# Building the attention operand in quarters of a head, with GpSimd sharing the products

**Trace summary.** One profiled execution on the slowest core, in us unless ns is written; L12 is line 12 of the kernel. 1 busy time (PEld: TensorE's weight loads), 2 busy tenths in 40 slices (PEclk: granted clock), 3 DMA queues, 4 the chain that ended last, 5 costly groups with the idle time before them and its releaser, 6 DMA issues.

```text
span 715.8 us, 22925 instructions
## 1 busy us (share of the span) xinstructions
PE 618.3 (86%) x9998; PEld 535.4 (75%) x9998; DVE 574.6 (80%) x1043; ACT 517.0 (72%) x479; POOL 122.7 (17%) x150
## 2 busy tenths in 40 slices
PE   0899999999999962999898898997998998999750
PEld 0776666666666642999898898996998987999750
DVE  5884676564664546888999989999989999989988
ACT  1783655555465337999799897998997998997431
POOL 0000010100100110130221212212202302202474
PEclk9999999999999975899999999999999999999985
DMA  7883799998988022673892793866757927938622
GB/s 232 319 298 128 285 383 359 380 349 339 362 308 360 22 76 78 125 151 96 157 205 66 139 208 67 170 154 115 139 136 136 170 83 150 188 89 168 128 87 91
DMA packets 33632, 134.13 MB, mean 187 GB/s; under 512 B 3712, under 2 KB 12800, under 8 KB 24064
## 3 DMA queue, kind: packets, MB, share of 16 engines
q0 software_dynamic: 12672, 46.14, 34.3%
q1 hardware_dynamic: 20000, 86.19, 31.9%
q10 hardware_dynamic: 864, 0.36, 0.2%
HBM read 82.28 MB, written 4.26 MB: 121 GB/s over the span
## 4 chain that ended last, share of the span: by engine, by line
PE 46%; DVE 42%; ACT 5%; issue 4%; DMA 1%; SPq 0%; DVEq 0%; ACTq 0%
PE ps L1340 23%; PE ps L1417 16%; DVE arena_a L1032 9%; DVE arena_a L1023 6%; DVE arena_b L1053 4%; DVE arena_b L1032 4%; PE ps L1298 4%; DVE arena_a L1041 3%; ACT arena_a L684 3%; PE ps L1282 2%; DMA arena_b<-in_x_dram 1%; DVE arena_b L1041 1%; DVE arena_b L1023 1%; DVE arena_b L385 1%; DVE cent_hT L1200 1%
## 5 line engine op out<-in xcount | busy, mean ns | idle before, releaser
L1417 PE MATMUL ps<-arena_b,arena_a 128*128 128x99 bf16 x6144 | 293.7, 209 | 31.1 <-DVE arena_a L1032 25.7
L1417 PEld LDWEIGHTS ps<-arena_b,arena_a 128*128 128x128 fp8e4 x6144 | 282.0, 98 | 37.7 <-issue 17.0
L684 ACT ACTIVATE arena_a<-arena_a,nsj 128x2048 int8<-128x2048 f32 x136 | 263.1, 1994 | 20.3 <-PE ps L1417 19.1
L1340 PE MATMUL ps<-arena_b,adjT 128*128 128x388 bf16 x1024 | 174.4, 327 | 1.5 <-DVE arena_b L834 1.5
L1340 PEld LDWEIGHTS ps<-arena_b,adjT 128*128 128x128 fp8e4 x1024 | 99.0, 97 | 67.8 <-issue 1.8
L1032 DVE TENSOR_TENSOR arena_a<-arena_a,adjT 128x1024 uint32<-128x1024 uint32 x96 | 116.1, 1219 | 15.6 <-ACT arena_a L684 9.8
L570 ACT ACTIVATE adjT<-ps 128x1024 uint16<-128x1024 uint16 x64 | 62.4, 1020 | 84.4 <-PE ps L1298 84.3
L1417 PE MATMUL ps<-arena_b 128*128 128x99 bf16 x2048 | 101.7, 209 | 10.5 <-DVE arena_b L1032 10.2
L536 POOL DMA_DIRECT2D arena_a<-adjT x72 | 64.9, 901 | 261.1 <-PE ps L1417 261.1
L1417 PEld LDWEIGHTS ps<-arena_b 128*128 128x128 fp8e4 x2048 | 95.1, 98 | 11.7 <-issue 5.9
L684 ACT ACTIVATE arena_b<-arena_a,nsj 128x2048 int8<-128x2048 f32 x48 | 93.3, 1995 | 0.2
(11 more groups left out here) (161 smaller groups left out, 464.5 us busy)
## 6 DMA issues: line engine op xcount, KB each, us to landing
arena_a<-in_adj_dram SPq DMA_DIRECT2D x64, 1024.0 KB, 6.9
arena_a<-adjT POOLq DMA_DIRECT2D x72, 512.0 KB, 6.0
arena_a<-si_rows SPq DMA_DIRECT2D x8, 1024.0 KB, 6.9
arena_b<-adjT POOLq DMA_DIRECT2D x16, 512.0 KB, 5.0
arena_b<-in_x_dram SPq DMA_DIRECT2D x4, 512.0 KB, 7.2
arena_b<-in_x_dram SPq DMA_DIRECT2D x16, 128.0 KB, 5.2
x_rows<-arena_b SPq DMA_DIRECT2D x16, 128.0 KB, 2.3
arena_a<-x_rows SPq DMA_DIRECT2D x2, 1024.0 KB, 6.9
```

The source lines that it names most:

```text
L684: last = nc.scalar.activation(unit_i8[slot(u)][:, :, p], srow[g], ACT.Sign, scale=-1.0, bias=nsj[:, h, jj * 4 + 2 * k + p:jj * 4 + 2 * k + ...
L1340: last = nc.tensor.matmul(ps_l0[s % 2][B % 2], adj_f8[:, J // 2, B * P:(B + 1) * P, J % 2], v0[:, J, :], start=(J == 0), stop=(J == NB - 1))
L1417: return nc.tensor.matmul(ps_acc[:, n // 2, at:at + W1], unit_f8[slot(u)][:, n * P:(n + 1) * P, p], v1[:, group].rearrange("q s c -> q (s ...
```

**Starting point.**

- time, median of three runs: 717.03 us (715.88 to 718.68)
- time of the profiled execution: 717.72 us
- span of its trace: 715.8 us
- PE / DVE / ACT / POOL busy: 618.3 / 574.6 / 517.0 / 122.7 us
- chain that ended last: PE 46%, DVE 42%, ACT 5%, issue 4%
- matmuls of the second layer, L1417: x6144 from arena_b and arena_a, x2048 from arena_b
- 460 to 480 us, inside a pass: PE busy 20.00 us, 453 matmuls; DVE 19.51; ACT 20.00
- 480 to 500 us, a joint of two passes: PE 16.80, 349 matmuls; DVE 19.65; ACT 17.88
- 380 to 400 us, the same joint one head earlier: PE 16.48, 342 matmuls; DVE 19.65; ACT 17.42
- 420 to 440 us: PE 18.76, 422 matmuls; DVE 16.96; ACT 18.66
- adding DMAs arena_a<-adjT: 901 ns to issue, median 6.0 us from issue to landing
- joint near 484 us: sums from 484.02 us, 3.90 us; GpSimd's next DMA issue at 489.00 us

**Task.**

```python
def _L1_gnn_ref(x, adj, W, a, gamma, beta):
    ...
    h = (x @ W).reshape(N, H, D)
    a1, a2 = (a[:D, 0], a[D:, 0])
    si = jnp.einsum('nhd,d->nh', h, a1)
    sj = jnp.einsum('nhd,d->nh', h, a2)
    e = si[:, :, None] + sj.T[None, :, :]
    e = jnp.where(e > 0, e, ALPHA * e)
    mask = adj[:, None, :] > 0
    e = jnp.where(mask, e, NEG_INF)
    attn = jax.nn.softmax(e, axis=-1)
    out = jnp.einsum('nhm,mhd->nhd', attn, h).reshape(N, H * D)
    mu = out.mean(axis=-1, keepdims=True)
    var = out.var(axis=-1, keepdims=True)
    return gamma * (out - mu) * jax.lax.rsqrt(var + LN_EPS) + beta
...
h = jnp.maximum(_layernorm(x, axis=-1), 0.0)
x = x + _L0_gnn_ref(h, adj, ...)
h = jnp.maximum(_layernorm(x, axis=-1), 0.0)
x = x + _L1_gnn_ref(h, adj, ...)
```

**Modification.** The operand is built in four quarters of eight node blocks instead of eight chunks of four, with two product buffers instead of four. In heads 1 to 3 the products of quarters 0 to 2 move from VectorE to GpSimd, which starts them once the first bank of a joint is read; quarter 3's stays on VectorE. The lone rows' product (`fin_lone`) moves to GpSimd in all eight passes. `fin_near` and `fin_far` are joined into `fin_factors`. Unit 13 is no longer flipped by VectorE but by an adding DMA. Unit 10's second comparison moves from ScalarE to VectorE. In head 0 quarter 0 is made wholly on VectorE, in two halves. The places of the casts and subtractions in the lists of ScalarE and VectorE are set by new tables. Left out of the diff below: the two product buffers, the buffer of the lone rows (`lone_rows`, over constants that are no longer used by then), the sizes `QB` = 8 and `NQ` = 4, and new semaphores.

```diff
@@ -266,6 +265,8 @@
         v1_made = sem("v1_made")
+        v1_half = sem("v1_half")
+        lone_made = sem("lone_made")
         v1_prod = sem("v1_prod")
@@ -290,10 +291,10 @@
         DVE_Q = (1, 2, 3)
-        DVE_UNITS = (1, 3, 5, 7, 9, 11, 12, 13, 15)
+        DVE_UNITS = (1, 3, 5, 7, 9, 10, 11, 12, 13, 15)
         DVE_CMPS = len(DVE_UNITS)
-        FLIPPED = (1, 3, 13, 14, 15)
-        FIN_STEPS = 7
+        FLIPPED = (1, 3, 14, 15)
+        FIN_STEPS = 5
         OG = 4
@@ -335,10 +336,20 @@
-        V1_STARTS = {c - 4: (0, c) for c in range(5, NCH)}
+        V1_PRODUCTS = {0: (0, 2), 2: (0, 3)}
+        V1_HIGHS = {1: (0, 1), 2: (0, 2), 4: (0, 3)}
+        V1_RESTS = {1: (0, 1), 2: (0, 2), 4: (0, 3)}
+        V1_MIDDLES = {2: (0, 1), 3: (0, 2), 5: (0, 3)}
+        V1_LOWS = {2: (0, 1), 3: (0, 2), 5: (0, 3)}
+        EARLY_MIDDLES = [2]
         for h in range(1, HEADS):
-            for c in range(NCH):
-                V1_STARTS[(2 * h - 1) * PAIRS + 2 + c] = (h, c)
+            at = (2 * h - 1) * PAIRS
+            V1_HIGHS.update({at + 5: (h, 0), at + 7: (h, 1), at + 9: (h, 2), at + 11: (h, 3)})
+            V1_RESTS.update({at + 5: (h, 0), at + 7: (h, 1), at + 10: (h, 2), at + 11: (h, 3)})
+            V1_MIDDLES.update({at + 6: (h, 0), at + 9: (h, 1), at + 11: (h, 2), at + 12: (h, 3)})
+            V1_LOWS.update({at + 6: (h, 0), at + 9: (h, 1), at + 11: (h, 2), at + 12: (h, 3)})
+            EARLY_MIDDLES += [at + 9, at + 11]
+            V1_PRODUCTS[at + 10] = (h, 3)
@@ -353,47 +364,45 @@
-        def v1_chunk(h, c):
-
-            js = slice(c * CH, (c + 1) * CH)
-            prod4 = prods[(h * NCH + c) % PRODS]
-            dst = v1[:, c * 2 * CH:(c + 1) * 2 * CH]
-            return prod4, prod4.rearrange("p j b c -> p (j b) c"), dst, js
-
-        def v1_product(dve, h, c):
-            prod4, _, _, js = v1_chunk(h, c)
-            m = h * NCH + c
-            if m >= PRODS:
-                dve.wait_ge(v1_made, m - PRODS + 1)
-            elif m == PRODS - 1:
-                dve.wait_ge(exps_made, 4)
+        def v1_quarter(q, js=slice(0, QB)):
+
+            prod4 = prods[q % 2][:, js]
+            dst = v1[:, 2 * (q * QB + js.start):2 * (q * QB + js.stop)]
+            return prod4, prod4.rearrange("p j b c -> p (j b) c"), dst
+
+        def v1_product(eng, waiter, h, q):
+            prod4, _, _ = v1_quarter(q)
+            js = slice(q * QB, (q + 1) * QB)
+            if h * NQ + q >= 2:
+                waiter.wait_ge(v1_made, h * NQ + q - 1)
+            waiter.wait_ge(exps_made, 4 if q else 2)
             bd_h = bd[:, h, js, :]
-            nc.vector.tensor_copy(prod4[:, :, :, DH], bd_h)
+            eng.tensor_copy(prod4[:, :, :, DH], bd_h)
             rows = hx[:, js, h * DH:(h + 1) * DH]
-            nc.vector.tensor_tensor(prod4[:, :, :, 0:DH], rows.unsqueeze(2).to_broadcast([P, CH, 2, DH]),
-                                    bd_h.unsqueeze(3).to_broadcast([P, CH, 2, DH]), ALU.mult)\
+            eng.tensor_tensor(prod4[:, :, :, 0:DH], rows.unsqueeze(2).to_broadcast([P, QB, 2, DH]),
+                              bd_h.unsqueeze(3).to_broadcast([P, QB, 2, DH]), ALU.mult)\
                 .then_inc(v1_prod, 1)
-        def v1_first_rest(dve, h, c):
-            _, prod, dst, _ = v1_chunk(h, c)
-            dve.wait_ge(v1_hi, h * NCH + c + 1)
+        def v1_first_rest(dve, h, q):
+            _, prod, dst = v1_quarter(q)
+            dve.wait_ge(v1_hi, h * NQ + q)
             nc.vector.tensor_tensor(prod, prod, dst[:, :, 0, :], ALU.subtract).then_inc(v1_rest, 1)
-        def v1_low(dve, h, c):
-            _, prod, dst, _ = v1_chunk(h, c)
-            dve.wait_ge(v1_mid, h * NCH + c + 1)
+        def v1_low(dve, h, q):
+            _, prod, dst = v1_quarter(q)
+            dve.wait_ge(v1_mid, h * NQ + q)
             nc.vector.tensor_tensor(dst[:, :, 2, :], prod, dst[:, :, 1, :], ALU.subtract).then_inc(v1_made, 1)
-        def v1_high(act, h, c):
-            _, prod, dst, _ = v1_chunk(h, c)
-            act.wait_ge(v1_prod, h * NCH + c + 1)
+        def v1_high(act, h, q):
+            _, prod, dst = v1_quarter(q)
+            act.wait_ge(v1_prod, h * NQ + q + 1)
             if h > 0:
-                act.wait_ge(rest_used, (h - 1) * (2 * NU) + NU + (c + 1) * (CH // 2) + 2)
+                act.wait_ge(rest_used, (h - 1) * (2 * NU) + NU + (q + 1) * (QB // 2) + 2)
             nc.scalar.activation(dst[:, :, 0, :], prod, ACT.Copy).then_inc(v1_hi, 1)
-        def v1_middle(act, h, c):
-            _, prod, dst, _ = v1_chunk(h, c)
-            act.wait_ge(v1_rest, h * NCH + c + 1)
+        def v1_middle(act, h, q):
+            _, prod, dst = v1_quarter(q)
+            act.wait_ge(v1_rest, h * NQ + q)
             nc.scalar.activation(dst[:, :, 1, :], prod, ACT.Copy).then_inc(v1_mid, 1)
@@ -472,7 +481,7 @@
-            sp.wait_ge(v1_made, HEADS * NCH)
+            sp.wait_ge(v1_made, HEADS * NQ)
             for to, vector in ((gam, gamma), (bet, beta)):
@@ -530,11 +539,34 @@
-            for u in added:
-                h, g, n = u // (2 * NU), u // NU % 2, u % NU
+            def add_adjacency(h, g, n):
+                u = (2 * h + g) * NU + n
                 pool.wait_ge(q_used, u + 3)
...
                                accum_op=ALU.add).then_inc(rest_in[slot(u)], 16)
+
+            def summing(h, g):
+                pool.wait_ge(bank_read, (2 * h + g + 1) * BANKS + 1)
+
+            def rows_for_lone(h, g):
+                if h + g > 0:
+                    pool.wait_ge(head_out, 2 * h + g)
+                nc.gpsimd.tensor_tensor(lone_rows, lone[:, g * GB:(g + 1) * GB].unsqueeze(2).to_broadcast([P, GB, DH]),
+                                        hsum1[:, h:h + 1, 0:DH].to_broadcast([P, GB, DH]), ALU.mult)\
+                    .then_inc(lone_made, 1)
+
+            for h in range(HEADS):
+                for g in range(2):
+                    for n in range(NU):
+                        if n not in FLIPPED:
+                            add_adjacency(h, g, n)
+                    summing(h, g)
+                    if g == 0 and h < HEADS - 1:
+                        v1_product(nc.gpsimd, pool, h + 1, 0)
+                        v1_product(nc.gpsimd, pool, h + 1, 1)
+                    if g == 1 and h < HEADS - 1:
+                        v1_product(nc.gpsimd, pool, h + 1, 2)
+                    rows_for_lone(h, g)
@@ -700,13 +732,7 @@
             for k, t_k in enumerate((t_b, t_c)):
                 nc.scalar.activation(ac[:, :, k, :], t_k, ACT.Exp).then_inc(exps_made, 1)
-            for c in range(1, 4):
-                v1_high(act, 0, c)
             compare_unit(0, 0, 0, 1)
-            for c in range(1, 4):
-                v1_middle(act, 0, c)
-            v1_high(act, 0, 4)
-            v1_middle(act, 0, 4)
@@ -716,12 +742,14 @@
                             compare_unit(h, g, jj, 0)
-                        if at - 4 in V1_STARTS:
-                            v1_middle(act, *V1_STARTS[at - 4])
+                        if at in EARLY_MIDDLES:
+                            v1_middle(act, *V1_MIDDLES[at])
                         if at > 0:
                             compare_unit(h, g, jj, 1)
-                        if at - 2 in V1_STARTS:
-                            v1_high(act, *V1_STARTS[at - 2])
+                        if at in V1_MIDDLES and at not in EARLY_MIDDLES:
+                            v1_middle(act, *V1_MIDDLES[at])
+                        if at in V1_HIGHS:
+                            v1_high(act, *V1_HIGHS[at])
@@ -1061,59 +1089,57 @@
             def fin_done(w, n):
...
-            def fin_near(h, g):
+            def fin_factors(h, g):
                 dve.wait_ge(bank_read, (2 * h + g + 2) * BANKS)
                 dve.wait_ge(exps_made, 4)
-                nc.vector.tensor_tensor(near, near, ac[:, h, 0, g * GB:(g + 1) * GB].unsqueeze(2)
-                                        .to_broadcast([P, GB, C1]), ALU.mult).then_inc(fin_steps, 1)
-
-            def fin_far(h, g):
-                nc.vector.tensor_tensor(far, far, ac[:, h, 1, g * GB:(g + 1) * GB].unsqueeze(2)
-                                        .to_broadcast([P, GB, C1]), ALU.mult).then_inc(fin_steps, 1)
+                factors = ac[:, h, :, g * GB:(g + 1) * GB].rearrange("p k n -> p n k")
+                nc.vector.tensor_tensor(res, res, factors.unsqueeze(3).to_broadcast([P, GB, 2, C1]), ALU.mult)\
+                    .then_inc(fin_steps, 1)
             def fin_both(h, g):
+                fin_done(2 * h + g, 1)
+                nc.vector.tensor_tensor(near, near, far, ALU.add).then_inc(fin_steps, 1)
+
+            def fin_den(h, g):
                 fin_done(2 * h + g, 2)
-                nc.vector.tensor_tensor(near, near, far, ALU.add).then_inc(fin_steps, 1)
-
-            def fin_den(h, g):
-                fin_done(2 * h + g, 3)
                 nc.vector.scalar_tensor_tensor(out=head_den, in0=lone[:, g * GB:(g + 1) * GB], scalar=float(N),
...
```

(160 more changed lines are left out.)

**Estimate beforehand.** VectorE's backlog at pass joints was taken as the bound, TensorE's rate as the cap. Of some 20 us saved, 12 us plus 0.5 us from the last pass, less 0.5 to 1 us for the first quarter, gave 705.5 us (697 to 714).

**Outcome.** Run time went up by 2.8%.

The changed kernel took 737.04 us (median of four runs, 733.5 to 740.52) against 716.62 us before: a ratio of 1.028, 95% interval 1.022 to 1.0339. It is slower by about 20 us, where 705.5 us was forecast.

The account below looks back on a forecast made before the run.

Parts of the forecast that it names:

- VectorE's backlog at the joints of passes: Second layer's eight passes: VectorE's backlog after the sums sets the price, busy 19.65 of 20 us; TensorE's rate caps the gain.
- 2.7 us per pass off VectorE: Per pass: lone rows' product 0.69 us, quarter products 1.8 us, joined factors and longer instructions 0.3 us; some 20 us in all.
- the strongest way to the other side: Late in each pass: unit 13's adding DMA may land after TensorE wants it; slower overall had chance 0.09.
- the landing time: Unit 13's adding DMA: 0.9 us of issue and 6.0 us to landing, against five units, 7.0 us, before TensorE wants it.
- an unfavourable case: Unit 13's addition, with GpSimd's products delaying unit 0's: 2 us late twice a pass would give 725 us.
- The gain that was forecast: Whole kernel: 12 us reaching the end and 0.5 us from the last pass, less 0.5 to 1 us for the first quarter.
- loss from the new first quarter: Head 0: splitting the first quarter into halves may cost 0.5 to 1 us.
- the 1.5 us that the prediction let reach the end: Per pass: of about 2.7 us saved on VectorE, 1.5 us reach the end, as VectorE already has slack elsewhere; 12 us.
- GpSimd's share: At a joint: about 4.7 us of GpSimd work, 1.45 us per 512 elements, fitting in 4 to 5 us of idle time.
- unit 0's first: After a joint: GpSimd's products delay unit 0's adding DMA; part of the 2 us late twice a pass, 725 us.
- taking a flip (1.22 us) from VectorE pays for the tenth comparison: VectorE, each pass: one comparison more, 1.28 us, and one flip less, 1.22 us, come out even.

**Why the prediction was wrong.**

The prediction said: VectorE's backlog at the joints of passes sets the price; the change takes 2.7 us per pass off VectorE, of which 12 us in all reach the end; 705.5 us. As the strongest way to the other side it named the adding DMA of unit 13 (the transfer of adjacency that turns a unit's near weights into far weights), and gave "slower" a chance of 0.09.

**The main cause.** The change gives the turn of unit 13, of the sixteen units of a pass, to a DMA of 512 KB issued by GpSimd. In all eight passes that DMA landed 9.7 to 11.0 us after its issue, because SyncE issued a 1,024 KB load within 1.9 us of it, and TensorE's waits for such DMAs rose from 2.5 to 28.4 us. With this one unit turned by VectorE again and everything else of the change kept, the kernel took 707.9 us instead of 737.0 us. With unit 13 left to the DMA and only the 1,024 KB loads started after it, it took 708.5 us. Both ways the whole loss was gone. With nothing but unit 13's DMA put into the kernel before, it took 730.5 us against 717.9 us.

**The step that failed: the landing time.** The prediction set 0.9 us of issue and a landing of 6.0 us against a deadline of 7.0 us, five units of 1.41 us. The deadline was about right: in the fourth pass TensorE came to a stop 6.8 us after the issue. The 6.0 us was the median of 72 transfers, most of which ran with no 1,024 KB load beside them; unit 13's took 10.9 us there. The median was the wrong statistic for a transfer with a fixed place in the pass. What shares that place could be read in the trace of the kernel before, at the end of its fourth pass (timeline of GpSimd's and SyncE's issues):

```profile
467.34 0.86 POOL L536 DMA_DIRECT2D arena_a<-adjT  x1 [1.98 <-PE ps L1417]
470.20 0.86 POOL L536 DMA_DIRECT2D arena_a<-adjT  x1 [2.00 <-PE ps L1417]
472.89 0.33 SPq L453 DMA_DIRECT2D arena_a<-si_rows  x1
```

Adding DMAs go out 2.9 us apart. The next place in the row, 473.1 us, is unit 13's, and the row load stands 0.2 us ahead of it. That load starts when the pass's comparisons are done, which is about when the late units are multiplied, so in the changed kernel the two met in all eight passes. In the pass above unit 12's DMA, the last one before the change, had 2.7 us of lead on the load and landed in 6.0 us. But the lead was not always so long. In the third pass:

```profile
421.41 0.86 POOL L536 DMA_DIRECT2D arena_a<-adjT  x1 [1.99 <-PE ps L1417]
...
422.25 0.34 SPq L453 DMA_DIRECT2D arena_a<-si_rows  x1
...
430.86 3.03 PE L1417 MATMUL ps<-arena_b,arena_a 128*128 128x99 bf16 x64 [1.24 <-DMA arena_a<-adjT]
```

```profile
arena_a<-adjT POOLq DMA_DIRECT2D x1, 512.0 KB, 9.4
```

Here the lead is 0.84 us, the landing takes 9.4 us, and TensorE waits 1.2 us for it. In the first, third, fifth and seventh pass of the kernel before, unit 12's DMA was 0.7 to 0.9 us ahead of the load and landed in 8.1 to 9.4 us. So the collision and its size stood in the trace before the change, at little cost there: 2.5 us of waits for adding DMAs in all.

The Trainium skill, page "DMA: Bandwidth & Descriptors", section "Queues, rings and completion order", says that each DMA engine takes turns among the queues that it has work for. The runs agree as far as landings tell: side by side both transfers are late (9.7 to 11.0 us for the 512 KB, 8.1 to 9.9 us for the load), apart they take 5.6 to 6.5 us and 4.6 us (median of the row loads). That they take turns packet by packet is not shown by a run here.

**What the waits cost.** Against the kernel with unit 13 turned by VectorE the changed one has 28.2 us more of waits for adding DMAs (28.4 against 0.2), 7.0 us less of waits for masks (9.8 against 16.8), and 9.7 us more of TensorE busy time (625.5 against 615.8) for the same 9,998 multiplications. That sums to 30.9 us, the difference of the two spans (737.1 and 706.2); the small waits left out cancel. The busy time goes with the clock: after the wait of 4.15 us in the fourth pass the granted clock averaged 0.60 over the next 6.6 us, and 94 multiplications were done where 149 fit at the full clock, 2.4 us lost (with unit 13 turned by VectorE, the same stretch ran at the full clock and held 140). In the same place behind the other long waits it averaged 0.74 or 0.75 five times (110 to 115 multiplications, 1.5 to 1.7 us lost) and 0.55 once, in the last pass.

The prediction had an unfavourable case, 2 us late twice a pass, and wrote 725 us for it. That sum is wrong as it stands: 4 us in each of eight passes are 32 us, and on its own 705.5 us they give 737.5 us. That this meets the measured 737.0 us is luck. What happened is one wait of 3.2 to 4.2 us in each of seven passes, and the lower clock behind it, which the prediction left out. The case was priced too low and its chance was set too low.

**The gain that was forecast is there, but made up otherwise.** With unit 13 turned by VectorE the rest of the change is worth 10 us (717.9 to 707.9 us), against 11.5 forecast. By the traces of these two kernels, taken from the first bank sum of one joint of passes to that of the next:

- First pass: its joint comes 6.8 us earlier (334.17 to 327.37 us), of which 2.2 us is an earlier first multiplication (278.70 to 276.46 us). The prediction had feared 0.5 to 1 us of loss from the new first quarter. The quarter is now made wholly on VectorE, without the trips to ScalarE; that this is the reason is argued, and no run took it apart.
- Six middle passes: 49.53 and 50.77 us by turns became 48.30 and 50.62 us, 0.7 us per pass on average, and not the 1.5 us that the prediction let reach the end. Putting one comparison of 1.28 us per pass back from VectorE to ScalarE made no difference that is clear of noise (707.1 against 707.9 us): 3.6 us fewer waits for masks, but 3.9 us more for adding DMAs, as unit 12's DMA then met the load in three passes. Whether VectorE's load still sets the pass once the loads are out of the way stays open.
- Last pass and tail: the last pass fell from 52.1 to 48.3 us and the tail (from the last joint's first sum to the end) rose from 28.6 to 33.8 us. Most of both comes from the place of GpSimd's additions of beta. Its list is in order, and the changed one waits for the last joint before them. The prediction did not see this. It is close to neutral: letting them run earlier made the tail 6.4 us shorter and the last pass about 6 us longer (709.4 against 707.9 us).

**GpSimd's share was priced too high, and it was not the trouble.** The prediction took 1.45 us for a product of 512 elements, from the additions of beta in the kernel before, which are another operation. Beside the bank sums a product took 1.04 us, and with unit 13 turned by VectorE the eight sums still took 3.90 us. The adding DMAs behind it, unit 0's first, were not held up as the prediction feared: with unit 13 turned by VectorE, TensorE waited 0.2 us in all for adding DMAs.

The prediction's statement that taking a flip (1.22 us) from VectorE pays for the tenth comparison was right in VectorE's busy time and worth nothing in the end: with all big loads out of the way the DMA for unit 13 reached 708.5 us, the flip on VectorE 707.9 us, with the same 16.8 us of waits for masks.

**What to carry to other kernels.**

A transfer with a fixed place in the schedule is priced by what else is in flight at that place, not by the median of its kind: look up the other queues' issues in the few microseconds around its slot, look at the longest landing and where it stands, and keep a deadline well over it. The kernel before had landings of up to 9.4 us for the transfer right before the one that the change added. When a transfer becomes critical, look for loads that could start later at no cost: here two added waits in SyncE's list, which moved the loads to 8 us behind unit 13's DMA, were worth 28 us. And when TensorE is made to wait about 4 us, add what the lower clock takes afterwards (1.5 to 2.4 us a wait in the middle passes here).

**What the runs showed of the hardware.**

- A 512 KB adding DMA within SBUF landed in 5.6 to 6.5 us behind three of its kind with no load near it. With a 1,024 KB load issued 0.4 to 0.8 us ahead of it, it took 10.7 to 11.0 us; with the load 2 us ahead, 7.8 to 9.3 us; with the load 0.7 to 0.9 us behind it, 8.1 to 10.2 us; with the load 2.7 us behind it, 5.5 to 6.0 us. The load landed in 4.6 us alone (median) and in 8.1 to 9.9 us beside it.
- GpSimd operations with SBUF operands can hold up a VectorE mask (two SBUF inputs, 1.22 us elsewhere): it took 7.50 us beside four additions in a row, and 6.49 us beside four of them in the kernel before. Reductions out of PSUM on VectorE ran unslowed beside GpSimd's products (3.90 us for eight, with and without), where GpSimd's product for the lone rows took 1.04 to 1.06 us; the same product beside that mask took 1.39 us. The Trainium skill, page "GPSIMD Engine Reference", section "8. Key points", names contention with VectorE instructions that have two SBUF inputs; both measurements agree.
